# New orders for the five engines of a 32-sequence decoder kernel, and a full 128x128 transpose for the softmax sums

## What was changed

The calls of all five engines stand in a new order, in the start, in the loop and in the end; the spelled-out start and end are longer and the loops shorter (on TensorE n = 12 to 24 in place of 7 to 26). The number of buffers stays as it was, and no function but `turn_sums` and the zeroing differs. `oden` grows from 32 to 128 rows, is zeroed once, and is turned with the full 128x128 identity, of which `denominators` reads the first 32 columns as before. Explicit waits ahead of calls whose own functions, or earlier waits of the same engine, cover them are left out in many places. Below are the parts outside the lists, and of the lists the loops of TensorE and ScalarE, part of that of VectorE, and the first loads.

```diff
-        oden = sb("oden", [H, T])
+        oden = sb("oden", [P, T])
...
             load("masks")
             load("columns")
+            load_w12(0)
+            load_w12(1)
             load("heads")
-            load_w12(0)
             load_x(0)
-            load_w12(1)
-            load_x(1)
+            load("Wk")
             load("Wv")
             load("Wr")
             load_w12(2)
-            load("Wk")
+            load_x(1)
...
-                e.transpose(bank_o[:, 0:H], oden[:, :], ident[0:H, 0:H]).then_inc(sem("pe_dT"), 1)
+                e.transpose(bank_o[:, 0:P], oden[:, :], ident[:, :]).then_inc(sem("pe_dT"), 1)
...
@@ TensorE, the loop @@
-            for n in range(7, 27):
-                e.wait_ge(sem("dve_ze0"), n - 3)
-                up(n - 4, 2, bank_a)
-                e.wait_ge(sem("act_oT1"), n - 2)
-                turn_sums(n - 3)
+            for n in range(12, 25):
+                e.wait_ge(sem("dve_rd"), n - 2)
+                turn_x(n)
                 e.wait_ge(sem("dve_o"), n - 4)
                 values_r(n - 1, 0)
-                e.wait_ge(sem("dve_rd"), n - 2)
-                turn_x(n)
-                e.wait_ge(sem("act_qdense"), n - 1)
                 scores_max(n - 2, 1)
                 e.wait_ge(sem("act_xT"), n + 1)
                 turn_out(n - 3)
...
                 project_v(n)
+                e.wait_ge(sem("act_ex0"), n - 1)
+                scores_x(n - 2, 1)
                 e.wait_ge(sem("act_expv"), 2 * (n - 1) + 1)
                 values_x(n - 2, 0)
-                e.wait_ge(sem("act_ex0"), n - 1)
-                scores_x(n - 2, 1)
                 e.wait_ge(sem("dve_vz"), n + 1)
                 up(n - 3, 0, bank_a)
                 e.wait_ge(sem("act_kT"), n + 1)
                 up(n - 3, 1, bank_b)
                 e.wait_ge(sem("dve_yz"), n)
                 project_out(n - 1)
-                e.wait_ge(sem("act_ex1"), n - 1)
-                scores_r(n, 0)
+                e.wait_ge(sem("dve_ze1"), n - 2)
+                up(n - 3, 3, bank_b)
                 e.wait_ge(sem("act_oT0"), n - 1)
                 values_x(n - 2, 1)
-                e.wait_ge(sem("dve_ze1"), n - 2)
-                up(n - 3, 3, bank_b)
+                scores_r(n, 0)
                 e.wait_ge(sem("dve_x1"), n)
                 down(n - 4, 0)
                 down(n - 4, 1)
                 e.wait_ge(sem("dve_Ra0"), n + 1)
                 turn_queries(n - 1)
+                e.wait_ge(sem("act_oT1"), n - 1)
+                turn_sums(n - 2)
+                e.wait_ge(sem("dve_ze0"), n - 2)
+                up(n - 3, 2, bank_a)
...
@@ ScalarE, the second half of the loop @@
                 out_odd(n - 3)
+                rstd_log("q", n)
+                rstd_exp("q", n)
                 rstd_log("x", n - 2)
+                normalise_q(n)
                 rstd_exp("x", n - 2)
                 normalise_x(n - 2)
-                rstd_log("q", n)
-                rstd_exp("q", n)
                 e.preload_act_table_set(TABLE_GELU)
-                normalise_q(n)
                 queries_x(n - 2)
                 x_turned(n)
...
@@ VectorE, part of the loop @@
+                stats_q(n)
+                gelu_max(n - 5, 1)
+                scaled_y(n - 2)
+                gelu_pow2(n - 5, 1)
+                spread_v(n - 1)
                 gated_y(n - 2)
-                gelu_pow2(n - 5, 1)
+                gelu_round(n - 5, 1)
                 up_out(n - 4, 0, bank_a)
+                gelu_quantised(n - 5, 1)
                 up_out(n - 4, 1, bank_b)
-                gelu_round(n - 5, 1)
-                gelu_quantised(n - 5, 1)
+                norm_mv("q", n)
                 first_sum(n - 2)
                 stats_x(n - 2)
+                gelu_max(n - 4, 0)
                 norm_mv("x", n - 2)
-                gelu_max(n - 4, 0)
                 gelu_pow2(n - 4, 0)
+                up_out(n - 4, 3, bank_b)
                 decayed(n - 1, 0)
-                stats_q(n)
-                norm_mv("q", n)
+                denominators(n - 3)
                 second_out(n - 5)
                 residual(n - 5)
-                denominators(n - 3)
...
@@ GpSimd, zeros() @@
+                e.memset(oden[:, :], 0.0)
```

More of the change, by code:

```diff
@@ new lines, in _ @@
+            maxima_to_rows(11)
+            load_ctx(12)
+            hidden_turned(10)
+            gelu_turned(9, 1)
+            even_sums(11)
+            earlier_values(13)
+            store(8)
+            next_x(15)
+            odd_outputs(11)
+            queries_spread(12)
+            gelu_turned(10, 0)
+            maxima_to_rows(12)
+            hidden_turned(11)
+            earlier_values(14)
+            even_sums(12)
+            gelu_turned(10, 1)
+            load_ctx(13)
+            for n in range(16, 24):
+                store(n - 7)
+                odd_outputs(n - 4)
+                queries_spread(n - 3)
+                next_x(n)
@@ new lines, in _ @@
+            e.wait_ge(sem("dve_ze0"), 5)
+            up(4, 2, bank_a)
+            e.wait_ge(sem("dve_x1"), 7)
+            down(3, 0)
+            down(3, 1)
+            e.wait_ge(sem("act_oT1"), 6)
+            turn_sums(5)
+            e.wait_ge(sem("dve_Ra0"), 8)
+            turn_queries(6)
+            e.wait_ge(sem("dve_ze1"), 5)
+            up(4, 3, bank_b)
+            e.wait_ge(sem("dve_rd"), 6)
+            turn_x(8)
+            scores_max(6, 1)
+            e.wait_ge(sem("act_xT"), 9)
@@ new lines, in _ @@
+            up(5, 2, bank_a)
+            e.wait_ge(sem("dve_rd"), 7)
+            turn_x(9)
+            scores_max(7, 1)
+            e.wait_ge(sem("act_xT"), 10)
+            turn_out(6)
+            e.wait_ge(sem("dve_ze3"), 6)
+            project("g", 8, bank_b, "pool")
+            e.wait_ge(sem("dve_o"), 5)
+            values_r(8, 0)
+            e.wait_ge(sem("dve_mx1"), 8)
+            scores_max(7, 0)
+            e.wait_ge(sem("dve_ze2"), 6)
+            project("r", 9, bank_a, "pool")
@@ new lines, in _ @@
+            down(5, 0)
+            down(5, 1)
+            e.wait_ge(sem("act_oT1"), 8)
+            turn_sums(7)
+            e.wait_ge(sem("dve_Ra0"), 10)
+            turn_queries(8)
+            e.wait_ge(sem("dve_ze1"), 7)
+            up(6, 3, bank_b)
+            e.wait_ge(sem("dve_rd"), 8)
+            turn_x(10)
+            e.wait_ge(sem("dve_o"), 6)
+            values_r(9, 0)
+            scores_max(8, 1)
+            e.wait_ge(sem("act_xT"), 11)
+            turn_out(7)
+            e.wait_ge(sem("dve_ze3"), 7)
@@ new lines, in _ @@
+            scores_r(10, 0)
+            e.wait_ge(sem("dve_x1"), 10)
+            down(6, 0)
+            down(6, 1)
+            e.wait_ge(sem("dve_ze1"), 8)
+            up(7, 3, bank_b)
+            e.wait_ge(sem("dve_o"), 7)
+            values_r(10, 0)
+            e.wait_ge(sem("act_oT1"), 9)
+            turn_sums(8)
+            turn_queries(9)
+            e.wait_ge(sem("dve_ze0"), 8)
+            up(7, 2, bank_a)
+            e.wait_ge(sem("dve_rd"), 9)
+            turn_x(11)
+            scores_max(9, 1)
@@ new lines, in _ @@
+            values_x(23, 1)
+            scores_r(25, 0)
+            e.wait_ge(sem("dve_ze1"), 23)
+            up(22, 3, bank_b)
+            e.wait_ge(sem("dve_x1"), 25)
+            down(21, 0)
+            down(21, 1)
+            e.wait_ge(sem("dve_Ra0"), 26)
+            turn_queries(24)
+            e.wait_ge(sem("act_oT1"), 24)
+            turn_sums(23)
+            e.wait_ge(sem("dve_ze0"), 23)
+            up(22, 2, bank_a)
+            e.wait_ge(sem("dve_rd"), 24)
+            turn_x(26)
@@ L1724, in _ @@
             first_sum(2)
+            stats_q(4)
             stats_x(2)
@@ L1929, in _ @@
             hidden_quantised(5)
-            gelu_max(4, 1)
+            gelu_pow2(4, 1)
+            spread_v(8)
             scaled_y(7)
-            spread_v(8)
-            for n in range(9, 27):
+            gated_y(7)
+            stats_q(9)
+            up_out(5, 1, bank_b)
+            up_out(5, 0, bank_a)
+            gelu_round(4, 1)
+            gelu_quantised(4, 1)
+            first_sum(7)
+            stats_x(7)
+            norm_mv("q", 9)
+            gelu_max(5, 0)
+            gelu_pow2(5, 0)
@@ new lines, in _ @@
+            norm_mv("x", 7)
+            decayed(8, 0)
+            second_out(4)
+            up_out(5, 3, bank_b)
+            denominators(6)
+            gelu_round(5, 0)
+            differences(9)
+            gelu_quantised(5, 0)
+            residual(4)
+            normalise_o(6)
+            maxima(7, 1)
+            up_out(5, 2, bank_a)
+            mixed(9, "k")
+            maxima(7, 0)
+            stats_f(6)
+            norm_mv("f", 6)
+            decayed(8, 1)
+            mixed(9, "v")
@@ new lines, in _ @@
+            gelu_quantised(5, 1)
+            gelu_max(6, 0)
+            first_sum(8)
+            stats_x(8)
+            gelu_pow2(6, 0)
+            norm_mv("q", 10)
```

(329 more changed lines are left out.)

1690 lines of the change are left out of this document (1150 added, 540 removed).

## The computation

```python
def layer(x, ctx):                      # x (32, 128, 512), ctx (32, 128, 128)
    # 1: RWKV attention, r, k, v, g from mixes of a token and the one before it
    h = layernorm(x); xx = shift(h) - h
    r, k, v = (h + xx * maa_r) @ Wr.T + br, (h + xx * maa_k) @ Wk.T + bk, (h + xx * maa_v) @ Wv.T + bv
    g = silu((h + xx * maa_g) @ Wg.T + bg)
    y = decayed_attention(r, k, v)      # chunks of 64, a state of 16x16 per head
    y = (headnorm(y) * ln_g + ln_b) * g
    x = x + y @ Wo.T + bo
    # 2: cross attention, softmax(q k' / 4) v, no projections; keys = values = ctx
    x = x + softmax(heads(layernorm(x)) @ heads(ctx).T / 4) @ heads(ctx)
    # 3: feed-forward, operands rounded to int8 with one exponent per 32 channels
    f = bf16(layernorm(bf16(layernorm(x))) * w + b)
    return x + bf16(bf16(x') + bf16(mx(gelu(bf16(mx(f) @ mx(W1).T + b1))) @ mx(W2).T + b2))
```

## The kernel as it stood

| | before |
|---|---|
| device time, three runs | 1340.1 us (1339.9 to 1340.15) |
| the profiled execution, its time and its span | 1337.89 us, 1336.1 us |
| TensorE (PE) busy | 1245.8 us, 93% |
| VectorE (DVE) busy | 1129.2 us, 85% |
| ScalarE (ACT) busy | 799.7 us, 60% |
| GpSimd (POOL) busy | 657.0 us, 49% |
| mean granted TensorE clock | 0.981 |
| PE busy in 0 to 120 us | 103.1 us of 120 |
| PE busy in 200 to 1000 us | 788.7 us of 800 |
| PE busy in 1240 to 1337 us | 60.3 us of 97 |

### Profiler output for the unedited kernel

The page is one execution under the profiler, slowest core; times in us unless marked ns, Lnnn a source line. Parts: engine busy times, 40 slices in busy tenths (PEclk is TensorE's granted clock), DMA queues, the critical chain, the costliest instruction groups (busy, mean ns, idle before and its releaser), DMA issues.

```text
span 1336.1 us, 34631 instructions
## 1 busy us (share of the span) xinstructions
PE 1245.8 (93%) x13352; PEld 795.8 (60%) x13352; DVE 1129.2 (85%) x1960; ACT 799.7 (60%) x1565; POOL 657.0 (49%) x700
## 2 busy tenths in 40 slices
PE   4788999999999999999999999999999999999864
PEld 4656555666665566666556666665566666556421
DVE  7899888888888888888788888888888889889885
ACT  3344657566666666666667666666766665666541
POOL 6768354555454444545444454444454544444332
PEclk9889999999999999999999999999999999999987
DMA  7664332222232222222222212223221222231222
GB/s 242 166 150 122 83 82 50 58 58 59 64 71 71 71 38 56 61 61 71 71 71 50 55 52 64 68 71 71 56 52 51 66 64 70 52 80 37 63 54 52
DMA packets 137331, 97.09 MB, mean 73 GB/s; under 512 B 108112, under 2 KB 110160, under 8 KB 136400
## 3 DMA queue, kind: packets, MB, share of 16 engines
q1 hardware_dynamic: 137168, 94.87, 28.0%
HBM read 37.16 MB, written 8.39 MB: 34 GB/s over the span
## 4 chain that ended last, share of the span: by engine, by line
PE 62%; DVE 14%; issue 8%; ACT 6%; POOL 4%; DMA 4%; SPq 1%; ACTq 0%; POOLq 0%; DVEq 0%
PE bank_b L549 15%; PE bank_a L549 7%; PE bank_a L539 7%; PE bank_y L603 6%; PE rt L618 5%; PE rt L631 4%; PE rt L568 3%; PE bank_o L637 2%; PE bank_y L667 2%; PE bank_o L595 2%; DVE amax_g L1500 2%; PE bank_a L658 2%; PE bank_b L658 2%; DMA xin<-x 2%; DVE att L1430 1%
## 5 line engine op out<-in xcount | busy, mean ns | idle before, releaser
L3011 POOL TENSOR_TENSOR gmem<-gmem,unit_g 128x1024 bf16<-128x1024 bf16 x64 | 125.9, 1968 | 246.2 <-DVE unit_g L1512 246.2
L1459 DVE TENSOR_REDUCE negm<-rt 128x16 f32<-128x2048 f32 x64 | 146.3, 2285 | 5.7 <-PE rt L618 3.5
L2433 ACT ACTIVATE pT<-rt 128x2048 f32<-128x2048 f32 x64 | 120.0, 1875 | 26.4 <-PE rt L631 20.5
L667 PE MATMUL bank_y<-w2q,gmem 128*128 128x512 bf16 x512 | 121.3, 389 | 8.6 <-DMA gmem<-gmem 8.6
L549 PE MATMUL bank_a<-mix_r,w_Wr 128*128 128x128 f32 x1024 | 124.1, 280 | 0.9 <-POOL mix_r L2970 0.9
L549 PEld LDWEIGHTS bank_a<-mix_r,w_Wr 128*128 128x128 f32 x1024 | 119.4, 195 | 7.8 <-issue 7.7
L549 PE MATMUL bank_b<-mix_g,w_Wg 128*128 128x128 f32 x1024 | 120.4, 276 | 1.1 <-POOL mix_g L2970 1.1
L549 PEld LDWEIGHTS bank_b<-mix_k,w_Wk 128*128 128x128 f32 x1024 | 118.6, 193 | 4.5 <-issue 3.5
L549 PE MATMUL bank_b<-mix_k,w_Wk 128*128 128x128 f32 x1024 | 119.8, 275 | 0.8 <-DMA w_Wk<-Wk 0.8
L603 PE MATMUL bank_y<-w_Wo,yT 128*128 128x512 f32 x256 | 116.3, 597 | 3.9 <-issue 2.4
L549 PEld LDWEIGHTS bank_b<-mix_g,w_Wg 128*128 128x128 f32 x1024 | 116.8, 192 | 4.0 <-issue 3.2
(11 more groups left out here) (186 smaller groups left out, 2808.4 us busy)
## 6 DMA issues: line engine op xcount, KB each, us to landing
qx<-qdense SPq DMA_DIRECT2D x64, 224.0 KB, 3.0
context<-ctx SPq DMA_DIRECT2D x32, 384.0 KB, 3.2
gmem<-w SPq DMA_DIRECT2D x16, 512.0 KB, 4.2
xin<-x SPq DMA_DIRECT2D x32, 256.0 KB, 3.6
out<-x SPq DMA_DIRECT2D x32, 256.0 KB, 3.2
vp<-vz SPq DMA_DIRECT2D x32, 128.0 KB, 3.1
odense<-oT SPq DMA_DIRECT2D x128, 32.0 KB, 1.9
pT<-Wv SPq DMA_DIRECT2D x1, 1024.0 KB, 9.1
```

Of the source, the lines that this page charges most:

```text
L667: done = e.matmul(bank_y[:, :], gqT[:, t, :], w2q[:, t, :], start=(t == 0), stop=(t == FT - 1))
L1459: e.tensor_reduce(negm[:, 0:H].rearrange("p (g a j) -> p g j a", g=4, a=2)[:, :, 2 * i:2 * i + 2, :], rt[:, :].rearrange("p (g j a s) -> p ...
L2433: e.activation(pT[:, :, :].rearrange("p g n -> p (g n)"), rt[:, :], ACT.Exp, scale=float(D) ** -0.5).then_inc(sem(f"act_ex{i}"), 1)
L3011: e.tensor_tensor(blocks(half), blocks(half), per_block(unit[f"g{i}"], 32), ALU.mult).then_inc(sem(f"pool_gsc{i}"), 1)
```

## A guess before measuring

The prediction took TensorE to bound the kernel from about 120 us on. It summed 1340.1 - 10 (the wait) + 1 (the start), with zero for the transpose, to 1331 us, range 1322 to 1342 us.

## Measured

The edit hardly moved the run time (-0.46%).

The changed kernel takes 1334.2 us (median of 6 runs, 1330.5 to 1336.4) against 1340.1 us before (6 runs): ratio 0.9954, 95% interval 0.9942 to 0.9966, that is 6.2 us faster. The profiled execution took 1332.47 us, its span 1330.7 us.

The account below looks back on a forecast made before the run.

Parts of the forecast that it names:

- TensorE bounds the kernel in the loop, and only its idle rest can be won: Loop: TensorE busy 196.32 of 200 us, so an order can win only the idle 3.68, about 18 us over 1000 us.
- The wait for the normalised input goes, for some 10 us: Loop, `turn_x` waiting for ScalarE: the tile ready about a microsecond sooner, some 10 of 16.3 us back.
- Some of it would come back as other waits: Loop: the rest of the 16.3 us returns as waits of other calls, since `normalise_x` and the queries come later.
- The full transpose costs nothing: Transpose of the sums on TensorE: 128x128 in place of 32x32 put at zero, bounded at 3 us.
- The start costs 1 us: Loads at the start: second weight block ahead of the first x, key weights brought forward; plus 1 us.
- The way to the other side: Loop: `turn_x` ahead of `values_r` uncovers waits, 0.3 us more in each of 25 iterations, 1348 us; chance of slower 0.20.

## Afterwards

### Why the prediction was right, and where it missed

The main cause of the gain is one wait of TensorE in each iteration of the loop, for the normalised input of the next sequence. Its chain runs from the issue of the load of x over its statistics on VectorE to `normalise_q` on ScalarE. The change puts all three earlier: in an iteration of the loop the statistics start 17.0 us ahead of `turn_x` in place of 4.1, and the tile is ready 3.5 us ahead of it in place of just in time. With only the load and the statistics moved in the kernel before, three calls in all, the steady period of the loop fell from 38.55 to 38.04 us and the time from 1339.0 to 1328.5 us (ratio 0.9928), and TensorE was busy for 200.00 us of 200. The whole change reaches 37.85 us per period and 1334.2 us.

Below, the loop is the stretch from the product with `headmean` of sequence 8 to that of sequence 25, in single profiled executions. The start is what lies ahead of it, the end what lies behind.

- TensorE bounds the kernel in the loop, and only its idle rest can be won: right for the larger part. The idle rest was 3.68 us in the stretch of 200 that the prediction took, and 11.3 us in the 800 from 200 to 1000 us, so less than the 18 us in 1000 that it counted. After the change hardly any is left. But the kernel with three moved calls has no idle time in the loop either and a period of 38.04 us, so the last 0.19 us of each period came from the spacing of matmuls, which the busy time does not show.
- The wait for the normalised input goes, for some 10 us: right in mechanism, and in size near enough. Outside the first wait of the program it fell from 16.3 to 0.8 us, in the loop from 9.8 us in 17 times to none. The loop gained 10.7 us. With the small transpose put back into the changed kernel it gained 8.8 us, so 1.9 us of the 10.7 are the transpose, which the prediction had put at zero. Of the 0.70 us per period, 0.51 are this wait (measured in the old order), 0.17 the transpose (measured in the new one), and the 0.02 left lie within what the runs can part. The reason given was incomplete: it named the statistics and the order on ScalarE and left out the load. The order on ScalarE was not needed: the kernel with three moved calls keeps the old one, and its loop has no wait left. With the statistics moved and the load left behind two transposes, the kernel took 1429.4 us.
- Some of it would come back as other waits: right, though little did. In the loop TensorE has 2.6 us of other waits after the change, 1.5 us of them for the row maxima, where it had 0.6 us.
- The full transpose costs nothing: this step was wrong, as it saves time. The prediction took the time from the start of the transpose to the start of the next matmul, 0.17 us for both sizes, and did not look at the group ahead of it. Back with the 32x32 transpose alone, the changed kernel had a period of 38.02 us and took 1337.3 us (ratio 0.9987 against 0.9954). The 32-row matmul stood 0.53 us behind the start of `turn_queries`, the 128-row one 0.43, and the next group followed after 0.18 and 0.11 us. The profile counts 9.5 us of idle time ahead of the weight load of the small transpose, in 28 places, and 3.6 us in 4 places ahead of that of the full one. The Trainium skill, TensorEngine Tiling (Array Packing), section Tiling Modes, Key Properties, says that a change of the tiling mode drains the engine. The trace is in keeping with that rule: the two spacings around the matmul are 0.17 us shorter together when all three groups stand at 128x128. The two sizes differ in rows and in columns at once, and no run parted these, so that the mode is the cause is argued and not shown.
- The start costs 1 us: this term was mis-sized. In the two profiled executions the start took 6.5 us more, and this is the largest miss of the sum. The prediction looked only at the loads. They were not what bound: the first x was ready 4 us sooner, but VectorE had other work ahead of the mix for k, TensorE waited 3.17 us for it, and the projection of k started at the same time as before. Of the 6.5 us, 3 to 4 come between sequences 4 and 7 in both executions that have the new start, the changed kernel's and the one with the small transpose put back (121.71 and 122.52 us against 118.68 to 118.84 in six with the old one), where 3.5 us of short waits stand in place of 0.8. The rest is no larger than what the start varies by from one execution to the next. The kernel with the old start and end, the three moved calls and the full transpose took 1326.0 us, 0.5% less than the whole change by their ratios; in the profiled executions 5.4 of the 6.6 us between them lie in the start and 1.4 in the loop. What the new start costs is thus seen in the total too. Which of its moves costs the 3 us was not tried.
- The way to the other side, that `turn_x` ahead of `values_r` loses its cover: it did not come, since the normalised input was 3.5 us early.

With the sizes of the two profiled executions the sum would have been 1340.1 - 8.8 (the loop but for the transpose) - 1.9 (the transpose) + 6.5 (the start) - 1.2 (the end), which is 1334.7 us. The misses have unlike signs: the loop as a whole gained about what was forecast for the wait alone, because the transpose made up for what the wait fell short. That part of the agreement is luck, and so is the end, for which the prediction had no term. The start, 5.5 us over its term, is what left the prediction 3 us low.

One could think that the new order keeps VectorE and GpSimd out of each other's way. It does not: VectorE's busy time rose from 1129.2 to 1175.6 us. In the loop one addition to `yT`, before and after, and what GpSimd ran at the second:

```profile
604.01 0.68 DVE L1446 TENSOR_TENSOR yT<-yT,gh 128x512 f32<-128x512 f32 x1
```
```profile
758.57 2.02 DVE L1849 TENSOR_TENSOR yT<-yT,gh 128x512 f32<-128x512 f32 x1
```
```profile
758.13 1.90 POOL L3953 TENSOR_TENSOR gmem<-gmem,unit_g 128x1024 bf16<-128x1024 bf16 x1 [0.20 <-DVE unit_g L1915]
```

The same operation takes three times as long in its new place, where GpSimd is at work until 760.03 us and the addition ends 0.56 us later; at 604.01 us in the kernel before GpSimd is idle. The Trainium skill, GPSIMD Engine Reference, section Key points, says that GpSimd shares its SBUF interfaces with VectorE and contends with instructions of two SBUF inputs. This addition has two such inputs, and the trace is in keeping with that; no run here took GpSimd away. From 600 to 800 us no wait of TensorE is put down to it, so it costs nothing there.

### What to carry to other kernels

When one engine is busy for 98% of a loop, find the one wait left and follow it back to the DMA issue that starts it, over every engine; then move the whole chain, since half of it moved cost 90 us here. Read a matmul's price from the start of the group ahead to the start of the group behind, not from its own duration. And look at the start of the program by milestones of its own: here the reordering that won 10.7 us in the loop gave back at least 3 us of it before the loop had settled. And count the records of a group before you call a short gap ahead of it a wait.

### What the runs showed of the hardware that was not expected

- A 32x32 transpose between 128-row matmuls (0.24 us by its own duration) costs more than a 128x128 one (0.27 us), by 0.17 us in a period behind `turn_queries` and ahead of `up`, 0.06 us behind `up` and ahead of `values_r`.
- In the kernel with only the statistics moved, a wait of 4.0 us on average in each iteration (67.8 us in 17) lengthened the period by 5.5 us: after a wait of 3.26 us `down` took 6.16 us in place of 3.40 us, and the granted clock was 0.93 over 400 us of the loop. Waits of 0.5 us left it at 1.00.
- The start of the same code varies from one execution to the next: in six executions with the old start sequence 7 was reached between 325.7 and 330.1 us, nearly all of it before sequence 4, while the periods of the settled loop repeat to 0.01 us.
